# Reordering the interleaved normalisation, the attention and the squares in a convolution and attention kernel

**Profile.** One profiled execution on the slowest core, in us unless ns is written; L12 is line 12 of the kernel. 1 busy time (PEld: TensorE's weight loads), 2 busy tenths in 40 slices (PEclk: granted clock), 3 DMA queues, 4 the chain that ended last, 5 costly groups with the idle time before them and its releaser, 6 DMA issues.

```text
span 1381.8 us, 25002 instructions
## 1 busy us (share of the span) xinstructions
PE 1220.4 (88%) x8358; PEld 730.6 (53%) x8358; DVE 924.6 (67%) x1940; ACT 578.2 (42%) x1111; POOL 131.6 (10%) x134
## 2 busy tenths in 40 slices
PE   5665999999999787887888779999999998999996
PEld 4662444544445565665555534444454455556654
DVE  4888666666665377777787666666666645777775
ACT  3332332233332555555655222333223326766762
POOL 4000000000000023323323310000000000000000
PEclk9887999999999899999999789999999998999997
DMA  9756444444443324355342295444444420223312
GB/s 159 155 112 222 127 126 127 133 133 129 127 125 90 47 51 115 116 141 141 90 125 48 68 306 134 132 128 122 130 133 131 130 57 0 95 94 141 141 48 94
DMA packets 141542, 163.07 MB, mean 118 GB/s; under 512 B 67536, under 2 KB 133328, under 8 KB 137504
## 3 DMA queue, kind: packets, MB, share of 16 engines
q1 hardware_dynamic: 140400, 161.80, 42.2%
q10 hardware_dynamic: 1072, 0.35, 0.2%
HBM read 135.94 MB, written 26.18 MB: 117 GB/s over the span
## 4 chain that ended last, share of the span: by engine, by line
issue 42%; PE 36%; DVE 13%; ACT 4%; POOL 3%; DMA 2%; DVEq 0%; SPq 0%; POOLq 0%; ACTq 0%
PE ps L638 18%; PE ps L693 3%; PE ps L623 3%; PE ps L784 3%; PE ps L616 3%; POOL rstd L550 2%; DVE zs L1101 2%; PE ps L719 2%; PE ps L834 2%; DMA xball<-x 2%; DVE var L1193 2%; DVE sg L1071 2%; PE ps L824 1%; DVE xball L1219 1%; DVE zs L1205 1%
## 5 line engine op out<-in xcount | busy, mean ns | idle before, releaser
L910 ACT ACTIVATE zs<-ps 127x448 f32 (+1 forms) x128 | 120.5, 941 | 430.6 <-PE ps L638 430.6
L638 PE MATMUL ps<-xs,tabs 128*128 128x432 f16 (+3 forms) x1344 | 251.8, 343 | 3.3 <-DVE xs L1152 3.2
L638 PE MATMUL ps<-xs,mb 128*128 128x432 f16 (+3 forms) x1344 | 249.7, 342 | 0.0
L1148 DVE CAST xs<-xs 128x448 f16<-128x448 f32 x128 | 50.4, 393 | 213.5 <-ACT xs L904 213.5
L638 PEld LDWEIGHTS ps<-xs,tabs 128*128 128x128 f16 x1344 | 126.7, 98 | 125.4 <-issue 18.3
L638 PEld LDWEIGHTS ps<-xs,mb 128*128 128x128 f16 x1344 | 126.4, 98 | 119.9 <-issue 21.4
L1132 DVE TENSOR_TENSOR xs<-zs,xs 128x448 f16<-128x448 f16 (+1 forms) x128 | 118.6, 927 | 19.4 <-DVE xs L1129 12.0
L719 PE MATMUL ps<-sg,mixT 128*128 128x448 f32 x224 | 110.2, 575 | 20.4 <-DVE ps L1226 17.4
L1149 DVE TENSOR_REDUCE xsum<-xs 128x448 f32 (+1 forms) x128 | 115.2, 900 | 0.0
L784 PE MATMUL ps<-xball,ftb 128*128 128x448 f32 x224 | 101.6, 580 | 14.3 <-DVE ftb L1290 9.5
L550 POOL TENSOR_TENSOR rstd<-var,k 128x8 f32<-128x8 f32 x56 | 94.2, 1681 | 155.3 <-DVE var L1196 155.3
(11 more groups left out here) (151 smaller groups left out, 1542.0 us busy)
## 6 DMA issues: line engine op xcount, KB each, us to landing
xball<-x SPq DMA_DIRECT2D x20, 1568.0 KB, 8.9
tabs<-tabm_dram SPq DMA_DIRECT2D x64, 448.0 KB, 3.5
mb<-tabm_dram SPq DMA_DIRECT2D x64, 448.0 KB, 3.8
y<-xball SPq DMA_DIRECT2D x15, 1568.0 KB, 5.3
tabs<-tab_dram SPq DMA_DIRECT2D x64, 168.0 KB
mb<-tab_dram SPq DMA_DIRECT2D x64, 168.0 KB
xs<-x SPq DMA_DIRECT2D x8, 896.0 KB, 6.4
xs<-x SPq DMA_DIRECT2D x8, 672.0 KB, 5.4
```

What stands on the lines that cost most here:

```text
L638: mm = nc.tensor.matmul(bank[:, cols(lo, hi)], tm[j][:, a, o:o + P], x2h[:, j % 2, b, cols(lo + d, hi + d)], start=(n_ == 0), stop=(n_ == ...
L910: nc.scalar.activation(channel(c)[0:VALID, :], ps[0:VALID, 2 + j % 2, 0:COLS], ACT.Copy).then_inc(conv_kept, 1)
```

**Timings so far.**

- time, median of 3: 1384.4 us (1384.24 to 1384.93)
- the profiled execution: its own time, its span: 1383.67 us, 1381.8 us
- busy over the span: PE, DVE, ACT, POOL: 1220.4, 924.6, 578.2, 131.6 us
- one step of the first half (second Gram copy L1234, 609.66 to 650.64): 41.0 us
- from 520 to 830 us, idle: DVE L1205 for POOL: 45.2 us over 32 waits
- the same stretch: ACT L949 for PE L693: 60.9 us over 32 waits
- the same stretch: PE L719 for DVE L1226: 13.2 us over 6 waits

**Computes.**

```python
# x: (32, 64, 56, 56) f32
mu = x.mean(axis=1); var = x.var(axis=1)             # layer norm over channels
x1 = (x - mu) * rsqrt(var + EPS) * ln_g + ln_b
x2 = silu(dw_conv3x3(x1))
s  = dw5x5(x2) + dw7x7_dilated2(x2) + dw1x9(x2) + dw7x1(x2)
s  = s * sigmoid(x2.mean(axis=(2, 3)) @ w_gate.T)
m  = einsum('oc,bchw->bohw', w_mix, s)               # the mix
m  = group_norm(m, 8) * gn_g + gn_b
x  = x + 0.1 * (s + alpha * silu(m))                 # y
q, k, v = split(einsum('oc,bcn->bon', std_weight(qkv_w), y) + b)
attn = softmax(l2(q) @ l2(k).T * temperature)        # per head, over channels
out  = y + einsum('oc,bcn->bon', std_weight(proj_w), attn @ v) + proj_b
```

**Patch.** The same operations are issued in another order. `normalise_next` of a slot stands one place later, that of slot 6 in the next step. DVE squares mix 0 at group 2 and mix 2 at group 4. The attention pieces stand one group later on DVE, on PE behind the group's mix; the centring stands behind the mix, and ACT's squares of stage one stand behind silus.

```diff
-SQ_SLOT = {1: 0, 5: 2}
+SQ_SLOT = {2: 0, 4: 2}
 # PE
                             transposes(g)
-
-                        if back and g in (0, 3, 4):
-                            attention({0: 0, 3: 4, 4: 5}[g])
-                        if g in (1, 3, 5):
-                            centre_next(g // 2)
+                        if back and g in (4, 5):
+                            attention(g)
                         if front and g:
                             mix(g - 1)
-                        if back and g == 1:
-                            attention(2)
+                        if g in (2, 4, 6):
+                            centre_next(g // 2 - 1)
+                        if back and g in (1, 2):
+                            attention({1: 0, 2: 2}[g])
 # ACT
-                        if back and g == 4:
+                        if back and g == 5:
                             act.wait_ge(max_ready, prev + 1)
...
+                        if front and g:
+                            keep_mix(g - 1)
+                        if g in (2, 4, 6):
+                            square_next(g // 2 - 1)
                         if back and g == GROUPS - 1:
                             act.wait_ge(wpa_ready, prev + 1)
...
-                        if front and g:
-                            keep_mix(g - 1)
-                        if g in (1, 3, 5):
-                            square_next(g // 2)
...
-                        if g in (5, 6):
-                            square_next(g - 1)
                         if front:
                             silu3(g)
+                        if g == 5:
+                            square_next(4)
...
-                        if g == 5:
-                            square_next(6)
+                        if g in (3, 5):
+                            square_next(5 + (g == 5))
 # DVE
                     def normalise_next(slot):
-                        if h + 1 == HALVES or not back:
+                        mo = (i - 1) * GROUPS + slot
+                        if h + 1 == HALVES or mo < 0:
                             return
...
                         attention(0)
-                        attention(1)
                     for g in range(GROUPS):
-                        if back and 1 <= g <= 5:
-                            attention(g + 1)
+                        if back and g:
+                            attention(g)
                         if front:
                             skip(g)
                             if g in SQ_SLOT:
                                 mix_square(SQ_SLOT[g])
-                        if g in (2, 4, 6):
+                        if g in (3, 5):
+                            normalise_next(g // 2 - 2)
                             sums_next(g // 2 - 1)
-                        if g in (3, 5):
-                            normalise_next(g // 2 - 1)
...
                         mix_square(SQ_V[-1])
-                    normalise_next(2)
+                    normalise_next(1)
+                    sums_next(2)
...
                             keep_final(0)
-                        sums_next(3)
+                        normalise_next(2)
...
                             skip_sum(g - 2)
-                        if g == 3:
-                            normalise_next(3)
-                    sums_next(4)
+                        if g == 1:
+                            sums_next(3)
+                    normalise_next(3)
                     if front:
                         skip_sum(GROUPS - 2)
-                    normalise_next(4)
+                    sums_next(4)
                     if front:
                         skip_sum(GROUPS - 1)
                     for slot in (5, 6):
+                        normalise_next(slot - 1)
                         sums_next(slot)
-                        normalise_next(slot)
+                    if not front:
+                        normalise_next(GROUPS - 1)
```

More of the change, by code:

```diff
@@ L1199, in normalise_next @@
                     def normalise_next(slot):
-                        if h + 1 == HALVES or not back:
+                        mo = (i - 1) * GROUPS + slot
+                        if h + 1 == HALVES or mo < 0:
                             return
-                        mo = (i - 1) * GROUPS + slot
                         dve.wait_ge(rstd1_ready, mo + 1)
@@ L1205, in normalise_next @@
                         v.scalar_tensor_tensor(
-                            out=z_out(i - 1, slot),
+                            out=z_out(mo // GROUPS, mo % GROUPS),
                             in0=ps[0:VALID, ONE_BANKS[mo % 2], :].rearrange("p (r b c) -> p r b c", r=GRP, b=2),
```

**Estimate beforehand.** VectorE's in-order queue was taken to bind in first-half steps. 1384.4 - 14 (first half) + 7 (second half) = 1377.4, said as 1378.5 us for queue coupling; range 1369 to 1388.

**Effect.** The kernel now needs 1.5% less time.

The changed kernel takes 1362.04 us (median of 4 runs, 1360.89 to 1367.98), against 1384.66 us for the kernel before (4 runs). The ratio is 0.9845, with a 95% interval of 0.9832 to 0.9858: 22.6 us faster. The profiled execution took 1360.93 us, its span is 1359.1 us, 22.7 less than before.

The account below looks back on a forecast made before the run.

Parts of the forecast that it names:

- 14 us gained in the first half: Steps of the first half: each 2 us less, over seven steps -14 us.
- 7 us lost in the second: Steps of the second half: attention and group statistics 1 us later by the queues' order, +7 us over seven steps.
- coupling between the queues: Whole kernel: coupling eats some of the 14 us, so 1378.5 us was said instead of 1377.4.
- Attention 2.4 us earlier: First-half step: with slot 6's normalisation moved into the next step, attention starts about 2.4 us earlier.
- About 1 us gained at the sixth mix: First-half step: earlier third square removes PE's 2.20 us wait; about 1 us is left, as attention ends later.
- About 0.9 us given back by the third sum ahead of the group statistics: First-half step: the third sum stands where only a normalisation stood ahead of the statistics, giving back about 0.9 us.
- the 1.96 us wait at the square: First-half tail: ScalarE idles 1.96 us at a centring's square while a ready silu stands behind; no gain put down.
- The way in which it was to end slower: First half: attention behind the first mix is delayed by the tail's gain; only +7 stays, 1391 us; chance of slower 0.20.

**Why the prediction was right in its direction and wrong in its size.**

It forecast 1378.5 us, at best 1369; the kernel takes 1362.0. The forecast was two terms, 14 us gained in the first half and 7 us lost in the second, with 1.1 us taken off for coupling between the queues. The 14 were seven steps at 2 us, though the parts named for a step (2.4 for the earlier attention, about 1 at the sixth mix, 0.9 given back) add up to 2.5. It is the term of the first half that failed: a steady step got 3.41 us shorter, and the half 26.3.

**The main cause.** In the kernel before, VectorE ended each first-half step by waiting 1.75 us for GpSimd's power and normalising slot 6, and only then copied the Gram matrix for the attention. The change lets that normalisation wait until the next step. With it alone put back into its own step, the changed kernel took 1381.9 us and its steady step 40.94 us, the 40.97 us of before; with it alone moved in the kernel before, that took 1368.0 us instead of 1384.4. Of the 26.3 us of the first half it is worth 15.3 us alone and 19.9 us on top of the other moves. Without it the other reorderings together gain 6.4 us over the seven steps, nearly all of it in the first four, and next to nothing in the steady ones: there their gain in the softmax stretch (about 2.0 us) is given back at the group statistics (1.35 us), in the tail (0.46 us) and at the norms (0.2 us).

**Attention 2.4 us earlier: right.** From slot 6's sum to the Gram copy it took 2.58 us before and takes 0.08 now, a gain of 2.50.

**The first missed step: nothing was put down for what the late start does to PE.** The forecast took the stretch from the Gram copy on as a sum of VectorE's work, and let the gain in it end in a balance of +1 and -0.9. But PE had nothing to do during that wait (2.15 us idle ahead of its first attention matmul), and behind it the granted clock (the share of TensorE's full clock) was 0.65 over 4.9 us: eight centring matmuls took 1.77 us where they take 1.05 at full clock, and the norms came late. Since the copy comes at once, the clock is 1.00 there, and the way from the copy to the norms takes 3.94 us instead of 4.83. With slot 6 put back alone the clock was 0.73 and that way 5.02 us. So the move is worth 3.4 us in a steady step and not 2.4 less what comes back. That the clock and not the wait alone does this is shown inside one kernel: with slot 6 put back, the same wait of 1.73 us stood in a step whose clock stayed at 1.00, and that step took 38.67 us instead of 40.94. By the Trainium skill (TensorE: Matmul & The Clock Gate, "What's actually happening") the array runs at 1.2 or 2.4 GHz by how busy it has lately been. The centring agrees with two such levels: 1.05 us at a clock of 1.00, 1.92 at 0.50, and the 1.77 us here at 0.59, part at one and part at the other.

**About 1 us gained at the sixth mix, whose wait of 2.20 us for VectorE's square goes: too low.** From the norms to the final matrix the step lost 1.86 us, and with slot 6 put back 2.03. But the wait of 2.20 us was no measure of it either. With VectorE's squares alone moved in the kernel before that wait disappeared and the first-half steps took 3.0 us more in all. With these squares alone put back in the changed kernel the first half took 1.1 us more. The wait had only covered others.

**About 0.9 us given back by the third sum ahead of the group statistics: right in kind, 1.38 us in size.** The sum stands ahead of the statistics as foreseen. In the step whose clock stayed at 1.00 the order gives back 0.57 us (5.38 us from the final matrix to the scale, 4.82 before). The other 0.82 us is the clock: the statistics' matmul stands behind a centring that takes 1.77 us, in a stretch at 0.78.

**The second missed step: ScalarE's squares behind the silus, named and put at nothing.** The forecast named the 1.96 us wait at the square, with a silu ready behind it, and put no term down for it. With this order alone put back the kernel took 1370.1 us, so it is worth 8.0 us on top of the rest, 7.5 of them in the first half. It is the largest term that the forecast left out. PE's wait for ScalarE ahead of the Gram matmuls, 15.2 us in the kernel before and 2.9 now, was 15.2 again. The tail did not get shorter for it (15.93 us before, 16.39 now), as VectorE has one more sum there; without it a step is 0.7 us longer, and twice 1.6.

**The second half, +7 us by an attention 1 us later in each step: right in kind, the sum in part by luck.** It grew by 7.6 us, and with the attention's order alone put back that whole loss went (steps of 27.03 us), while the first half lost only 2.4 us: 1357.45 us. The timeline agrees with the reason given: the first attention matmul stands behind the transposes and the first mix, 2.13 us behind the Gram copy instead of 0.72, and PE then waits 1.15 us for the softmax. But this makes a step 0.67 us longer and not 1 (27.80 us instead of 27.13), 4.7 us over seven steps. The other 2.9 us were not foreseen: in two of the seven steps the clock was 0.94, and these took 29.25 us. The forecast also had no term for VectorE's squares here. With them alone put back, the changed kernel took 1376.5 us, 12.8 us more in the second half, most of it in four steps at a clock of 0.89. So beside the late attention their new place is needed.

**The way in which it was to end slower, 1391 us, because the first half's attention starts behind the first mix: did not come.** With the attention's order put back the first half took 2.4 us more, so there the new order gains a little.

In sum: the first half gave 26.3 us where 14 were forecast, the second took 7.6 where 7 were, and some 4 us fell before the first, between the halves and at the end, which the forecast took as unchanged. Of these no run shows the cause by itself. With VectorE's squares alone moved the kernel before gained 2.1 us before the first Gram copy and 3.5 between the halves; with them alone put back the changed kernel lost 3.2 before the first copy but gained 2.5 between the halves. The later places of the other slots' normalisations and of the centrings were not tried by themselves, so what they are worth is open.

**What to carry to other kernels.**

At the seam of two steps, look for an in-order engine that waits for a small remote result nobody needs soon, with the head of the next step's longest chain behind it; move the consumer one step on, and let the remote engine work beside that chain. Price such a wait with what it does to the others: an idle PE can also pay in its clock behind the wait. A wait at a single matmul is no gain until the work behind it is shown to be free: try the move by itself, and read each stage of the kernel separately, as one order can pay in one stage and cost in another.

**What the runs showed of the hardware.**

- A wait of about 2 us on PE was followed by a fall of its clock: 0.65 over 4.9 us behind 2.15 us idle, and 0.73 over 5.1 us behind 1.73 us. In the changed kernel the fall lies at the softmax's end instead, 0.78 over 7.9 us around a wait of 1.17 us. It is not certain: of six first-half steps with the same wait of 1.73 us in one kernel, five had 0.69 to 0.73 behind it and one 1.00, and that one was 38.67 us long instead of 40.94. So short a wait can cost in what follows it.
- Kernels with equal instructions settle in different patterns of the clock: with the attention's order put back all seven steps of the second half took 27.03 us, at 1.00 in the two read; in the changed kernel two of seven took 29.25 us at 0.94; with VectorE's squares put back four of seven took some 31.3 us at 0.89. In the changed kernel the slow steps are the second and the sixth.
- A fully granted clock does not make the shortest step: with the attention's order put back, the first-half step ran at 1.00 and took 37.83 us; the changed kernel's at 0.95 took 37.56, and at 1.00 36.74.
- The Trainium skill (PSUM — Partial Sum Buffer, "Engine vs sequencer instructions") calls the queues of VectorE, ScalarE and GpSimd strict FIFO. The traces agree: the Gram copy, though its matrix was ready, started only after slot 6's 1.75 us wait and its normalisation.
